# Graph attention with routed experts: layer 1 without its node score store, and its edge lookups spread over sixteen blocks of products

### What is the reference?

```python
def gat_layer(x, W, a_src, a_dst, bias, src, dst, heads, out_c, concat):
    h = (x @ W).reshape(n, heads, out_c)
    al_s = jnp.einsum('nhc,hc->nh', h, a_src)
    al_d = jnp.einsum('nhc,hc->nh', h, a_dst)
    e = jax.nn.leaky_relu(al_s[src] + al_d[dst], 0.2)
    m = jax.ops.segment_max(e, dst, num_segments=n)
    ex = jnp.exp(e - m[dst])
    z = jax.ops.segment_sum(ex, dst, num_segments=n)
    alpha = ex / (z[dst] + 1e-16)
    msg = h[src] * alpha[:, :, None]
    out = jax.ops.segment_sum(msg, dst, num_segments=n)
    ...
# 3125 nodes, 768 features, 50000 edges sorted by dst
h = gat_layer(layernorm(x), W1, ..., heads=8, out_c=96, concat=True)      # layer 0
h = elu(h)
x = x + gat_layer(h, W2, ..., heads=1, out_c=768, concat=False)           # layer 1
# then 8 experts, top 2 of each node:
#   W1 = w_fast1 + m_gate1 * w_slow1 + h_fast1    (W2 alike)
#   x = x + sum over experts of gate * (relu(layernorm(x) @ W1 + b1)**2 @ W2 + b2)
```

### What does the change do?

In `features_next` the store of the layer 1 node scores to `score_tab[1]`, which no later instruction reads, and the wait for it are gone; `score_tab` is now layer 0's alone. In `products_scores` (layer 1), three groups go with each of sixteen blocks, before chunks 1, 3 and 5. The ring of low bits has 6 places in place of 8. The steps that hang on the end of the lookups (carries, exponential, transposes) move from block 12 and those after it to block 16 and those after it, the opening rows one block further. The pace of the stores in SyncE's program, and the places at which it and GpSimd's queue wait for the edge weights, are set anew. Layer 0 is as before.

```diff
+GPB1 = 3
+LO1 = 2 * GPB1
+LOOK_BLOCKS1 = GROUPS // GPB1
-STORES_BEFORE = 9
+STORES_BEFORE1 = 10
-OPEN_AT = 11
+OPEN_AT1 = 15
...
-                    sp.wait_ge(al_ready, NB + 1)
-                    sp.dma_start(score_tab[1].rearrange("(b p) h -> p b h", p=P), al_node[:, :, 0:1],
-                                 allow_slow_non_contiguous=True).then_inc(tab_st, 16)
-                    sp.wait_ge(tab_st, 16)
                     sp.wait_ge(unit_st, 16 * EARLY)
...
-                        if j == OPEN_AT:
+                        if j == OPEN_AT1:
                             pool.wait_ge(ex_st, 16)
...
-                    for G in range(GROUPS - LO):
+                    for G in range(GROUPS - LO1):
                         sp.wait_ge(pick_ready, G + 1)
-                        sp.dma_start(lo_b[G % LO], lo_rows[(G + LO) * (GT * P):(G + LO + 1) * (GT * P)].partition_broadcast(P)
-                                     ).then_inc(lo_in[G % LO], 16)
+                        sp.dma_start(lo_b[G % LO1], lo_rows[(G + LO1) * (GT * P):(G + LO1 + 1) * (GT * P)].partition_broadcast(P)
+                                     ).then_inc(lo_in[G % LO1], 16)
...
-                        if G >= SCAN_AT and (G - SCAN_AT) * LATE >= (stored + 1) * GPB * NB:
+                        if G >= SCAN_AT and (G - SCAN_AT) * LATE >= (stored + 1) * GPB1 * NB:
                             store(stored)
...
                     for j in range(stored, LATE):
-                        if j == STORES_BEFORE:
+                        if j == STORES_BEFORE1:
                             sp.wait_ge(ex_ready, 1)
...
-                    turn_of = {1: 0, 2: 1, 4: 2, 5: 3}
-                    assert len(turn_of) == GPB
-                    with pe.Fori(0, LOOK_BLOCKS // 2) as i:
+                    turn_of = {1: 0, 3: 1, 5: 2}
+                    assert len(turn_of) == GPB1
+                    with pe.Fori(0, LOOK_BLOCKS1 // 2) as i:
                         for j in range(2):
-                            products(i * 2 + j, j, lambda k: lookup(i * LO + (j * GPB + turn_of[k]), turn_of[k] % 2) if k in turn_of else None)
+                            products(i * 2 + j, j, lambda k: lookup(i * LO1 + (j * GPB1 + turn_of[k]), (j * GPB1 + turn_of[k]) % 2) if k in turn_of else None)
...
-                             (LOOK_BLOCKS + 5, 0): weights_out,
-                             (LOOK_BLOCKS + 5, 3): openings_out}
+                             (LOOK_BLOCKS1 + 5, 0): weights_out,
+                             (LOOK_BLOCKS1 + 6, 3): openings_out}
...
-                        if b == LOOK_BLOCKS + 3:
+                        if b == LOOK_BLOCKS1 + 3:
                             act.wait_ge(d_ready, 1)
                             nc.scalar.activation(src_s, src_s, ACT.Exp).then_inc(ex_ready, 1)
-                        if b == LOOK_BLOCKS + 5:
+                        if b == LOOK_BLOCKS1 + 5:
                             act.wait_ge(exT_ps, 1)
                             nc.scalar.activation(ex, tps[:, 0, 0:NT], ACT.Copy).then_inc(exT_ready, 1)
+                        if b == LOOK_BLOCKS1 + 6:
                             act.wait_ge(open_ps, 1)
...
-                    with dve.Fori(0, LOOK_BLOCKS // 2) as i:
-                        st.loop(i, LO * 3)
-                        for g in range(LO):
-                            picks(i * LO + (g + 1), (g + 1) % 2, (g + 1) % LO, i + (g + 1) // LO)
-                            masked(i * LO + g, g % 2)
+                    with dve.Fori(0, LOOK_BLOCKS1 // 2) as i:
+                        st.loop(i, LO1 * 3)
+                        for g in range(LO1):
+                            picks(i * LO1 + (g + 1), (g + 1) % 2, (g + 1) % LO1, i + (g + 1) // LO1)
+                            masked(i * LO1 + g, g % 2)
```

More of the change, by code:

```diff
@@ L128, in dram @@
             return nc.dram_tensor(name, shape, f32).ap()
-        score_tab = [dram(f"score_tab{l}", (NP, HEADS[l])) for l in range(2)]
+        score_tab = dram("score_tab", (NP, HEADS[0]))
         lo_rows = nc.dram_tensor("lo_rows", (EP,), bf16).ap()
@@ L380, in _ @@
                     sp.wait_ge(al_ready, 1)
-                    sp.dma_start(score_tab[0].rearrange("(b p) h -> p b h", p=P), al_node[:, :, 0:H]).then_inc(tab_st, 16)
+                    sp.dma_start(score_tab.rearrange("(b p) h -> p b h", p=P), al_node[:, :, 0:H]).then_inc(tab_st, 16)
                     sp.wait_ge(low_st, 16)
@@ L646, in features_next @@
             in_ld = [sem(f"in{j}" + L) for j in range(RB)]
-            y_ready, yT_ps, neg_ready, exp_ready, h_ready, al_ps, al_ready, tab_st, b_in, w_in, chain_v = (
-                sem(n + L) for n in ("y", "yT_ps", "neg", "exp", "h", "al_ps", "al", "tab_st", "b_in", "w_in", "dve"))
+            y_ready, yT_ps, neg_ready, exp_ready, h_ready, al_ps, al_ready, b_in, w_in, chain_v = (
+                sem(n + L) for n in ("y", "yT_ps", "neg", "exp", "h", "al_ps", "al", "b_in", "w_in", "dve"))
             rows = [ring[:, j * ROW:(j + 1) * ROW] for j in range(RB)]
@@ L858, in _ @@
                             pool.wait_ge(look_ps, max(1, n * FIRST_GROUPS // (NT - LOOKED) - 2))
-                        pool.indirect_dma_start(src_s[:, t, :], None, score_tab[0],
+                        pool.indirect_dma_start(src_s[:, t, :], None, score_tab,
                                                 bass.IndirectOffsetOnAxis(ap=src_p[:, t:t + 1], axis=0)).then_inc(gather_in, 16)
@@ L1098, in products_scores @@
                 sem(n + L) for n in ("col_set", "scale_in", "pick", "look_ps", "look_used"))
-            lo_in = [sem(f"lo_in{g}" + L) for g in range(LO)]
+            lo_in = [sem(f"lo_in{g}" + L) for g in range(LO1)]
             unit_in, unit_hebb, unit_fast, unit_st = ([sem(f"{n}{h}" + L) for h in range(US)] for n in ("unit_in", "unit_hebb", "unit_fast", "unit_st"))
@@ L1125, in products_scores @@
             unit = [spot(C) for _ in range(US)]
-            lo_b = [spot_r(GT * P // 2).bitcast(bf16) for _ in range(LO)]
+            lo_b = [spot_r(GT * P // 2).bitcast(bf16) for _ in range(LO1)]
             zero_row, open_rows = spot_r(NT), spot_r(P)
@@ L1255, in openings_out @@
                         nc.tensor.transpose(tps[:, 1, 0:NW], open_rows[0:NW, :], ident[0:NW, 0:NW]).then_inc(open_ps, 1)
[L1256 to L1261, removed]
-                             (LOOK_BLOCKS + 5, 0): weights_out,
-                             (LOOK_BLOCKS + 5, 3): openings_out}
+                    steps = {(LOOK_BLOCKS1, 0): lambda: carry_out(0, dst_s[:, NT - 1:NT]),
+                             (LOOK_BLOCKS1, 1): lambda: carry_back(0, 2),
+                             (LOOK_BLOCKS1, 4): lambda: carry_out(1, peak_s[:, NT - 1:NT]),
+                             (LOOK_BLOCKS1, 5): lambda: carry_back(1, 0),
+                             (LOOK_BLOCKS1 + 1, 2): lambda: carry_out(2, top[:, 0:1]),
+                             (LOOK_BLOCKS1 + 1, 3): lambda: carry_back(2, 1),
+                             (LOOK_BLOCKS1 + 5, 0): weights_out,
+                             (LOOK_BLOCKS1 + 6, 3): openings_out}
                     def before_chunk(b):
                         return lambda k: steps[b, k]() if (b, k) in steps else None
-                    for b in range(LOOK_BLOCKS, LOOK_BLOCKS + 7):
+                    for b in range(LOOK_BLOCKS1, LOOK_BLOCKS1 + 7):
                         products(b, b % 2, before_chunk(b))
-                    first = LOOK_BLOCKS + 7
+                    first = LOOK_BLOCKS1 + 7
                     assert first % 2 == 1 and (NB - first) % 2 == 0
@@ L1359, in _ @@
                     picks(0, 0, 0, 0)
-                    with dve.Fori(0, LOOK_BLOCKS // 2) as i:
-                        st.loop(i, LO * 3)
-                        for g in range(LO):
-                            picks(i * LO + (g + 1), (g + 1) % 2, (g + 1) % LO, i + (g + 1) // LO)
-                            masked(i * LO + g, g % 2)
-                    st.done(LOOK_BLOCKS // 2)
+                    with dve.Fori(0, LOOK_BLOCKS1 // 2) as i:
+                        st.loop(i, LO1 * 3)
+                        for g in range(LO1):
+                            picks(i * LO1 + (g + 1), (g + 1) % 2, (g + 1) % LO1, i + (g + 1) // LO1)
+                            masked(i * LO1 + g, g % 2)
+                    st.done(LOOK_BLOCKS1 // 2)
                     masked(GROUPS - 1, 0)
```

### Where does the old version spend its time?

How to read it: one execution, slowest core, us unless ns; L and a number is a source line. 1 busy time by engine, 2 the same in 40 slices (tenths; PEclk the granted TensorE clock), 3 DMA queues, 4 the chain that set the end, 5 groups by cost and what they waited for, 6 DMA issues and landing times. The chain is left out here.

```text
span 2346.7 us, 32245 instructions
## 1 busy us (share of the span) xinstructions
PE 1781.8 (76%) x8803; PEld 964.8 (41%) x8804; DVE 1313.8 (56%) x2948; ACT 687.7 (29%) x1707; POOL 1280.8 (55%) x1295
## 2 busy tenths in 40 slices
PE   1878877967777777575778967777777597899997
PEld 1346544522222222153444522223322276677775
DVE  6767776478888888594774024444444527122221
ACT  1611111311110111172222344544444261233332
POOL 5057774067777777321410257777777400577775
PEclk9989988999999999898999989998899886899998
DMA  5434321289999999895784989999999786588886
GB/s 183 128 81 107 73 55 30 96 282 338 340 339 338 339 339 338 301 262 150 197 245 104 246 295 355 353 353 357 357 355 354 255 283 253 112 140 137 135 142 99
DMA packets 178211, 542.44 MB, mean 231 GB/s; under 512 B 39169, under 2 KB 69612, under 8 KB 177874
## 3 DMA queue, kind: packets, MB, share of 16 engines
q0 software_dynamic: 99600, 379.31, 54.4%
q1 hardware_dynamic: 60242, 122.30, 15.3%
q10 hardware_dynamic: 18288, 39.93, 4.4%
HBM read 454.31 MB, written 87.12 MB: 231 GB/s over the span
## 5 line engine op out<-in xcount | busy, mean ns | idle before, releaser
L1694 PE MATMUL acc<-ring,work 128*64 128x384 f32 x880 | 183.2, 540 | 78.3 <-DMA ring<-feat_tab,src_t 39.6
L1476 PE MATMUL acc<-ring,work 128*64 128x388 f32 x880 | 182.8, 542 | 72.7 <-DVE ring L1453 58.5
L909 PE MATMUL acc<-wg,work 128*128 128x384 f32 x600 | 221.3, 516 | 7.3 <-ACT work L969 7.2
L1228 PE MATMUL acc<-wg,work 128*128 128x384 f32 x600 | 211.0, 500 | 18.7 <-ACT work L1285 18.7
L2128 POOL DMA_INDIRECT out_rows<-ring,wg x114 | 178.0, 1561 | 80.5 <-ACT ring L2225 58.2
L1603 POOL DMA_INDIRECT ring<-feat_tab,src_t x196 | 185.5, 947 | 59.7 <-issue 41.7
L1423 POOL DMA_INDIRECT ring<-feat_tab,src_t x196 | 185.3, 946 | 59.7 <-issue 44.4
L1453 DVE TENSOR_TENSOR ring<-ring,mps 128x776 f32<-128x776 f32 x196 | 185.1, 961 | 48.8 <-DMA ring<-feat_tab,src_t 46.8
L1772 ACT ACTIVATE work<-big,edges 128x64 f32<-128x64 f32 x392 | 135.9, 427 | 246.6 <-PE acc L1694 246.6
L859 POOL DMA_INDIRECT edges<-score_tab,src_p x168 | 166.3, 990 | 54.1 <-issue 52.8
L1662 DVE COPY work<-acc 64x384 f32<-64x384 f32 x100 | 56.0, 560 | 247.7 <-PE acc L1694 246.0
(11 more groups left out here) (383 smaller groups left out, 3457.1 us busy)
## 6 DMA issues: line engine op xcount, KB each, us to landing
ring<-lo_rows SPq DMA_DIRECT2D x49, 256.0 KB, 6.2
edges<-in_w_slow SPq DMA_DIRECT2D x28, 384.0 KB, 6.9
edges<-in_w_hebb POOLq DMA_DIRECT2D x28, 384.0 KB, 7.2
edges<-in_w_fast POOLq DMA_DIRECT2D x28, 384.0 KB, 8.4
unit_sum<-edges SPq DMA_DIRECT2D x28, 384.0 KB, 6.3
out_rows<-ring ACTq DMA_DIRECT2D x52, 192.0 KB, 4.5
feat_tab<-work ACTq DMA_DIRECT2D x25, 388.0 KB, 2.6
agg_raw<-work ACTq DMA_DIRECT2D x25, 388.0 KB, 5.5
```

The source lines that it names most:

```text
L909: m = nc.tensor.matmul(acc[:, sl * 2 + c, 0:C // 2], xT[sl][:, k, :], wg[:, k, c * (C // 2):(c + 1) * (C // 2)], start=(k == 0), stop=(k = ...
L1228: m = nc.tensor.matmul(acc[:, sl * 2 + c, 0:C // 2], xT[sl][:, k, :], wg[:, k, c * (C // 2):(c + 1) * (C // 2)], start=(k == 0), stop=(k = ...
L1476: m = nc.tensor.matmul(acc[c * WIN:(c + 1) * WIN, bank, 0:HALF], hot, row[:, c * HALF:(c + 1) * HALF], start=start, stop=True, skip_group_ ...
L1694: m = nc.tensor.matmul(acc[c * WIN:(c + 1) * WIN, bank, 0:n], hot, row[:, c * CHUNK:c * CHUNK + n], start=start, stop=True, skip_group_che ...
```

### What were the times without the change?

| what | value |
|---|---|
| time, median of 3 (lowest to highest) | 2342.52 us (2341.03 to 2344.23) |
| the profiled execution's own time | 2348.46 us |
| its span | 2346.7 us |
| TensorE matmul busy | 1781.8 us (76%) |
| VectorE busy | 1313.8 us (56%) |
| ScalarE busy | 687.7 us (29%) |
| GpSimd busy | 1280.8 us (55%) |
| products of layer 1 (L1228), 600 matmuls | 211.0 us busy, 18.7 us idle before, on ScalarE's L1285 |

### What happened to the run time?

Faster: a run takes 1.6% less time than it did.

The changed kernel takes 2306.60 us (median of 4, 2304.58 to 2309.84) against 2343.38 us for the kernel before in the same rounds (median of 4, 2341.03 to 2345.80). The ratio is 0.9838, with a 95% interval of 0.9824 to 0.9852: it is 37 us faster.

The account below looks back on a forecast made before the run. The prediction took every engine to wait on the score store at the stage boundary, and VectorE to pace the lookups. Its sum was 2342.5 - 17 - 31 + 5 = 2299.5 us, predicted as 2300, range 2291 to 2313.

Parts of the forecast that it names:

- what is given back: Layer 1 lookups and tail: 5 us of the gain lost to engine balance, shallower low-bit prefetch and less room for weight sums.
- the lookups would still end after about 153 us: Layer 1 products and lookups: lookups keep their length of about 153 us, with sixteen blocks done in place of twelve.
- The removed score store: End of layer 1's feature stage: every engine waits for the store's landing, so removing it gives about 17 us in full.
- Four blocks of products off the tail: Behind layer 1's lookups: four blocks of 7.74 us fall away, 31 us.
- The balance of TensorE and VectorE: During layer 1's lookups: TensorE's 9.3 us a block against VectorE's 9.4 leaves no room; part of the 5 us.
- Fewer places for low bits: Layer 1 lookups: the prefetch of the low bits gets shallower; part of the 5 us, not sized alone.
- The expert weight sums with less room: Layer 1 tail: stores wait for edge weights, ready at block 19 of 25 instead of 15; part of the 5 us.
- the way to the other side: Weight sum store frees its buffer late, ScalarE stalls, sums run some 50 us past last product: about 2350 us; slower 0.02.

### Why was the prediction right, and which term was too small?

The kernel was forecast at 2300 us and took 2306.6 us, 37 us less than before. Direction and the mechanism of both gains were right. One term was mis-sized: the 5 us taken off for what is given back measured 12, and the sentence that the lookups would still end after about 153 us was wrong by 10, for a reason that the forecast doesn't name.

**The removed score store, forecast 17 us: right.** The end of the feature stage waited for nothing but the landing of this store, 16.8 us for 12.5 KB in 3216 packets. Without it the next stage starts 0.6 us after the scores in place of 17.6. With the store removed alone the kernel took 2326.6 us against 2342.0, 15.4 us less.

**Four blocks of products off the tail, forecast 31 us: right.** While the lookups run VectorE sets the pace (3.13 us a group, jumps and waits included), so TensorE could do sixteen blocks of products beside them instead of twelve. The stretch behind the lookups fell from 111.2 to 82.1 us, 29 us. A block there took 7.74 us before and after. With the store kept and the rest of the change made, the kernel took 2324.6 us against 2342.0, 17.4 us less: the two parts add up to 32.8 of the 36.8 us, within the scatter.

**What is given back, forecast 5 us: too small, 12 us were measured.** The lookups grew from 153.6 to 163.8 us, 10 us, and the tail gave back the other 2. I had named three possible reasons, and priced them together without working out any of them:

- *The balance of TensorE and VectorE (9.3 against 9.4 us a block).* No cost of it shows. With GpSimd's 25 scatters spread between the sums of expert weights, the same sixteen blocks ran at VectorE's own 3.04 us a group, and the lookups took 153.5 us. With VectorE's loop written out they ran at 2.93 us a group, 8.8 us a block, so TensorE had more room than I had given it. I had put a lookup at 0.52 us of TensorE from busy times; by the periods it is (8.8 - 7.74) / 3 = 0.35 us. The ends of matmuls are modelled in the busy time, which is the likely reason.
- *Fewer places for low bits (6 in place of 8).* Not the main cause: with 8 places, VectorE's loop written out and the scatters in one row, VectorE still waited 13.9 us for low bits, and the lookups took 155.7 us; with 6 places, the loop written out and the scatters spread they took 143.7. A share of it is open: with 8 places and a loop of 24 groups the waits for low bits came to 7.9 us beside the loop's jump, for 12.5 in the changed kernel.
- *The expert weight sums with less room.* This cost about 2 us at the end, far from the 2350 us of the way to the other side that I had named. ScalarE waited 7.5 us for a load behind SyncE's wait for the edge weights; TensorE had no gap from it, but the last sums ran out 5.5 us behind the last feature store. With three more sums ahead of that wait it was 3.2 us.

**The main cause of the missing 7 us is one that I had not seen.** GpSimd's queue begins the stage with 25 scatters (small indirect transfers of node scores), 1.28 us apart. They hold back all sums of expert weights until 1119 us, with the DMA engines at a share of 0.20; then the sums of several units come at once, at 1.04 to 1.07 for 45 us. SyncE waits for the scatters (16 us without an issue) and then for the first sum (11 us more), and the low bits of the edge sources, without which VectorE can't make its picks, stand behind both waits in its program; once issued they land after 14.2 us (median). VectorE waited 12.5 us for low bits, for 4.2 before. Two runs show it. With SyncE's wait for the scatters moved from behind group 8 to behind group 30 the lookups took 156.9 us instead of 163.8; with the scatters also spread three at a time between the sums (and that wait behind group 36) they took 153.5 us, the waits for low bits came to 1.4 us and the kernel to 2298.3 us. About 0.9 us more, by estimate, are the two further jumps of VectorE's shorter loop. Both waits of SyncE were in the kernel before too, where they cost VectorE 2 us. Why it bore them better is not shown: it took 12.5 us a block in place of 9.4 (ScalarE's scaling is paced by blocks, so units now come a third faster), and it had 8 places in place of 6. No run changed either alone.

The sum with what was measured is 2343.4 - 17 - 31 + 12 = 2307.4 us, against 2306.6.

**A version that beats both** has the scatters spread over GpSimd's queue, three sums ahead of the wait for the edge weights, and VectorE's 48 groups without a loop: 2286.2 us, 0.9745 of the kernel before. Writing out the loop alone was worth 12.1 us in the median (2298.3 with it and the same queues) and 9.7 us in the lookups.

### What carries over to other kernels?

A queue that runs its program in order carries each wait to all that stands behind it, as SyncE's 16 and 11 us here to the low bits: before work is packed more tightly, read each queue's issues for gaps, and ask what stands behind them. A long row of small operations on a queue (32 us of scatters here) can hold back what comes after it and then let it go as a burst; spread it between the large transfers if its result is not needed soon. When two engines are balanced, the period of each alone decides which is worth work: measure it in a stretch without other waits, and look at what the loop itself costs.

### What did the hardware show that I had not expected?

- A loop's jump back on VectorE cost 0.4 us with a body of 6 or of 12 groups (3.47 to 3.51 us where a group takes 3.04), but 5.7 us with a body of 24 (8.71, with 5.86 us of idle time). The packets of the queue of kind "instruction" q14 were 59 in the two kernels with that body, 52 to 54 in the others. The Trainium skill (Runtime: NRT & Kernel Launch, "Instruction fetch mechanics") says that a taken branch whose target is outside the window of instructions held forces a fetch before execution goes on; the 5.7 us and the extra packets agree, and no run here looked at the fetch itself.
- The same section of the Trainium skill names this as one reason why kernels prefer full unrolling. Here the groups without a loop also ran faster between the jumps, 2.89 us in place of 3.04, 0.15 us a group, perhaps for constants in place of register values, and 144 us of straight code showed no gap like the jump's: the longest was 0.54 us of idle time, three times, 16 groups apart.
- The releaser named in a wait can be wrong at such a jump: one trace put 5.90 us down to low bits, another the same wait (5.86 us) to "issue". The 5.90 us are taken for the jump here because they stand at the same place and are as long.
